# ScalarE's scaled rows in front of its one-hot rows, in the finishing steps of a graph network kernel

**Trace summary.** How to read it: one execution, slowest core, us unless ns; L and a number is a source line. 1 busy time by engine, 2 the same in 40 slices (tenths; PEclk the granted TensorE clock), 3 DMA queues, 4 the chain that set the end, 5 groups by cost and what they waited for, 6 DMA issues and landing times.

```text
span 1772.9 us, 26852 instructions
## 1 busy us (share of the span) xinstructions
PE 1572.4 (89%) x8883; PEld 1271.5 (72%) x8883; DVE 1135.5 (64%) x2523; ACT 820.7 (46%) x1896; POOL 999.4 (56%) x1057
## 2 busy tenths in 40 slices
PE   5999999998889999989999987898899886788896
PEld 3778877787667778767887765777777775466664
DVE  6899999997345566645556553655555453478786
ACT  2235445454364434434434564545554553355452
POOL 3023444343777667766667776766667665456520
PEclk8999999999899899999999988999899898799998
DMA  6023222222345555555565475555555554566552
GB/s 192 12 72 127 87 89 88 87 88 83 116 128 173 160 159 172 178 171 153 165 183 179 145 222 175 175 173 181 171 180 179 179 173 138 149 205 209 190 169 73
DMA packets 88682, 263.63 MB, mean 149 GB/s; under 512 B 18555, under 2 KB 20603, under 8 KB 88546
## 3 DMA queue, kind: packets, MB, share of 16 engines
q1 hardware_dynamic: 47490, 149.05, 24.9%
q0 software_dynamic: 41056, 112.88, 22.9%
HBM read 210.64 MB, written 44.90 MB: 144 GB/s over the span
## 4 chain that ended last, share of the span: by engine, by line
PE 38%; DMA 25%; DVE 17%; ACT 8%; issue 6%; POOL 4%; SPq 1%; DVEq 0%; POOLq 0%; ACTq 0%
DMA sb_step<-y_rows 9%; DMA z_rows<-sb_step 6%; DVE sb_weights L1546 6%; DMA sb_step<-sb_acc 4%; DMA sb_step<-x_t 4%; PE bank L1007 4%; PE bank L973 3%; PE bank L975 3%; PE bank L974 3%; ACT sb_weights L1357 3%; PE bank L1075 2%; PE bank L1076 2%; PE bank L1077 2%; DVE sb_step L1727 2%; PE turn_bank L935 1%
## 5 line engine op out<-in xcount | busy, mean ns | idle before, releaser
L671 POOL DMA_INDIRECT sb_weights<-hidden_rows,sb_weights x830 | 827.3, 997 | 391.2 <-issue 220.0
L1357 ACT ACTIVATE sb_weights<-sb_const,sb_weights 128x125 f16<-128x125 f16 x880 | 266.5, 390 | 62.6 <-PE turn_bank L937 62.6
L1853 DVE TENSOR_TENSOR sb_acc<-sb_acc,turn_bank 125x257 f32 x220 | 92.3, 420 | 147.1 <-PE turn_bank L937 138.5
L1853 DVE TENSOR_TENSOR sb_acc<-sb_acc,bank 125x257 f32 x220 | 92.2, 419 | 120.4 <-PE bank L937 109.0
L1546 DVE TENSOR_TENSOR sb_weights<-sb_weights 128x512 f32<-128x512 f32 (+3 forms) x256 | 164.3, 683 | 3.6
L1275 ACT ACTIVATE sb_step<-sb_step 125x256 f32<-125x256 f32 x100 | 49.0, 504 | 212.0 <-DVE sb_step L1719 211.3
L638 POOL TENSOR_SCALAR sb_const<-sb_const 125x2 f32<-125x2 f32 x25 | 9.9, 397 | 239.6 <-ACT sb_step L1259 239.6
L776 PE MATMUL bank<-sb_w_parts,sb_x_high 128*125 128x512 f32 (+1 forms) x400 | 140.0, 350 | 0.0
L777 PE MATMUL bank<-sb_w_parts,sb_x_high 128*125 128x512 f32 (+1 forms) x400 | 135.5, 339 | 0.0
L778 PE MATMUL bank<-sb_w_parts,sb_x_low 128*125 128x512 f32 (+1 forms) x400 | 135.5, 339 | 0.0
L1361 ACT ACTIVATE sb_weights<-sb_weights,sb_const 128x1000 f16<-128x1000 f16 x110 | 124.2, 1129 | 3.6
(11 more groups left out here) (364 smaller groups left out, 4338.5 us busy)
## 6 DMA issues: line engine op xcount, KB each, us to landing
sb_step<-x SPq DMA_DIRECT2D x63, 500.0 KB
sb_step<-x_t SPq DMA_DIRECT2D x50, 500.0 KB, 6.1
sb_weights<-hidden_rows,sb_weights POOLq DMA_INDIRECT x830, 4.5
y_rows<-sb_step SPq DMA_DIRECT2D x25, 500.0 KB
sb_step<-y_rows SPq DMA_DIRECT2D x25, 500.0 KB
z_rows<-sb_step SPq DMA_DIRECT2D x25, 500.0 KB
sb_step<-z_rows SPq DMA_DIRECT2D x13, 504.0 KB
out<-sb_step SPq DMA_DIRECT2D x13, 500.0 KB
```

What stands on the lines that cost most here:

```text
L671: pool.indirect_dma_start(out=ring[:, r % RING * 2 + h, 0:HID], out_offset=None, in_=table, in_offset=bass.IndirectOffsetOnAxis(ap=row_of[ ...
L1357: mm = act.activation(hit[q % 2][:, i, :], iota_h[:, :], ACT.Abs, bias=less_lane[:, q * BP + i // 2, i % 2:i % 2 + 1])
L1853: dve.tensor_tensor(dst, dst, (BE, BH)[n % 2][0:P, 0:RW], ALU.add).then_inc(g_add, 1)
```

**Timings so far.**

| | before |
|---|---|
| time, median of 3 runs | 1771.27 us (1769.41 to 1774.01) |
| profiled execution, its own time | 1775.46 us |
| its span | 1772.9 us |
| PE busy | 1572.4 us, 89% |
| DVE busy | 1135.5 us, 64% |
| ACT busy | 820.7 us, 46% |
| POOL busy | 999.4 us, 56% |
| L1439, all 50 activations | 1531.3 to 1756.9 us, each 754 to 782 ns |

**Computes.**

```python
xn = _layernorm(x, axis=-1)
x = x + _L0_gnn_ref(xn, edge_index, W1, b1, W2, b2) + _L0_mix_ref(xn[None], ...)[0]
x = x + _L0_ffn_ref(_layernorm(x, axis=-1)[None], fc1_w, fc1_b, fc2_w, fc2_b)[0]

def _L0_gnn_ref(x, edge_index, W1, b1, W2, b2):
    h = jax.nn.relu(x @ W1 + b1) @ W2 + b2
    row, col = (edge_index[0], edge_index[1])
    agg = jax.ops.segment_sum(h[col], row, num_segments=h.shape[0])
    return h + agg

def _L0_ffn_ref(x, fc1_w, fc1_b, fc2_w, fc2_b):
    b, f, c = x.shape
    ll, lh, hl, hh = _haar_dwt2(x)
    ll_up = _interp_linear_last(ll, c)
    h = jax.nn.gelu(jnp.einsum('bfc,hc->bfh', ll_up, fc1_w) + fc1_b, approximate=False)
    ll_new = jnp.einsum('bfh,oh->bfo', h, fc2_w) + fc2_b
    return _haar_idwt2(ll_new, lh, hl, hh)
```

**Change tried.** In each finishing step ScalarE comes to the scaled rows of the next step directly behind the copy of the degrees, and to the one-hot rows behind them. Only ScalarE's list changes; the number of instructions, their sizes and the semaphores stay as they are.

```diff
@@ -1485,9 +1485,9 @@
                 tail_gelus(steps[b])
                 if b + 3 < STEPS:
                     copy_degrees(steps[b + 3])
-                hits_until(ahead + sum(counts[0:2]))
                 if b + 1 < STEPS:
                     scaled_rows(steps[b + 1])
+                hits_until(ahead + sum(counts[0:2]))
```

**After the run.** Change in run time: +0.67%.

The changed kernel takes 1783.34 us in the median of 10 runs (1774.28 to 1789.67), against 1771.13 us before (10 runs, 1768.29 to 1774.01). The ratio is 1.0067, 95% interval 1.0047 to 1.0086: slower by 12 us. The profiled execution has a span of 1784.5 us, with PE busy 1577.6 us, DVE 1135.0 us, ACT 822.3 us and POOL 997.0 us; the count of instructions is the same.

The account below looks back on a forecast made before the run. In-order TensorE was taken to be held by ScalarE in eleven finishing steps: the wait for scaled rows becomes a slightly longer wait for the copy, 9 - 6 = +3 us, partly absorbed by later waits, giving 1774 us, range 1767 to 1782.

Parts of the forecast that it names:

- 0.58 for no change: Whole kernel: chance 0.58 of a time within 0.3% of before; faster by more 0.12, slower by more 0.30.
- 9 - 6 = +3 us: Finishing stage, eleven batch steps: 9 us longer wait for the copy less 6 us regained before fc1; later waits may absorb part.
- TensorE's wait for the scaled rows goes: Eleven finishing steps: TensorE's idle time for ScalarE's scaled rows, 12.6 us in all, 1.1 us a step, is taken away.
- delays the copy by some 9 us in sum: ScalarE's list: idle time for VectorE's average row, 1.35 us without a batch, moves ahead of the batch; 9 us over eleven steps.
- 0.55 of the 0.76 us between copy and fc1 come back: Ahead of fc1: the first x1 product now runs in the wait, returning 0.55 us a step, eleven times 6 us.
- Later waits for sums absorb a part: Later in each step: TensorE's waits for sums may absorb part of the +3 us; no size given.
- The strongest way to the faster side: Batch steps: VectorE's average row is mostly ready, the copy isn't delayed, fc1 starts 0.6 us earlier in each; about 1765 us.

**Why the prediction was wrong.**

The prediction was 1774 us (1767 to 1782), with 0.58 for no change; measured were 1783.34 us, 12 us slower.

**The main cause of the outcome is TensorE's clock.** Moving the scaled rows ahead of the batch of one-hot rows turned ten waits of TensorE of 0.93 to 1.45 us into eleven of 1.16 to 2.60 us, and at five of them the granted clock fell from 2.4 to 1.2 GHz for some microseconds: the product that opens x1 then took 1.88 us in place of 1.02. With a useless product put into those waits, and nothing else altered, the waits stayed at 20.6 us in sum (11.1 us idle and the rest the product), the clock at 1.00, and the kernel took 1773.96 us (ratio to before 1.0007, interval 0.9986 to 1.0029, against 1.0067, interval 1.0047 to 1.0086, without it). The same product in the waits of the kernel before changed nothing (1772.37 us, ratio 0.9997). In the traces of the changed kernel with and without it 10.4 us of 19 steps hang on this. The clock over the whole span, known of every execution, agrees: 0.946 in mean for the changed kernel, 0.954 for the one with its waits filled. The step of the prediction that failed is the sum itself, "9 - 6 = +3 us": it took every product of TensorE as equally long whatever the wait in front of it, and so had no term for the clock.

The 12.23 us by which these 19 steps grew split into 10.37 us for the clock and 3.77 us for the order at full clock, less 1.91 us: by so much the 19 steps of the kernel before, which had one fall of the clock itself, were shorter with its waits filled.

- *TensorE's wait for the scaled rows goes, and ScalarE's copy of the transposed averages, which the product fc1 needs, becomes the new wait.* Right: 11.8 of the 12.6 us of waiting for the scaled rows went (0.8 us lay at the start of the stage, ahead of any batch, and stayed, so that only ten of the eleven waits belonged to batches), and fc1 waits 20.5 us for the copy in eleven steps.
- *ScalarE's idle time for VectorE's average row, no longer under the batch, delays the copy by some 9 us in sum.* Right in kind, too small: these idle times sum to 13.8 us in the changed kernel, and to about 13 us with the waits filled and the clock at 1.00.
- *0.55 of the 0.76 us between copy and fc1 come back, since the opening product now runs in the wait.* Slightly too small: fc1 starts 0.05 us after the copy, so 0.71 us came back, eleven times 7.8 us.
- *Later waits for sums absorb a part.* Right: between the same steps they went from 5.6 us to 1.1 us.
- *So +3 us.* As the cost of the order at full clock this comes out, at 3.8 us between the traces of the two kernels with filled waits, but partly by luck. The idle time was 4 us larger than forecast; 1.8 us more came back in front of fc1, and the waits for sums, to which the forecast gave no size, took 2.3 us (3.1 to 0.8 us between these two traces). It wasn't the cost of the change.
- *The strongest way to the faster side: fc1 starts 0.6 us earlier in each batch step, 1765 us.* It didn't occur. And where the batch was moved the other way, behind the GELUs, so that neither wait was left, the kernel took 1771.3 us, as TensorE then waited 18.9 us for the fetched sums.

The profile before had a sign of it. In the windows view from fc1 to fc1, two steps with a batch, of which the second holds a wait of 2.29 us for fetched sums:

```profile
core 0: us, PE busy (x) PEld busy (x) DVE busy (x) ACT busy (x) POOL busy (x), PEclk, DMA share, GB/s
1641.69:1651.37 9.68, 8.30 (x46) 6.08 (x44) 7.38 (x20) 6.50 (x16) 5.00 (x6) 1.00 0.57 194
...
1659.82:1672.24 12.42, 10.07 (x46) 7.24 (x45) 8.26 (x21) 6.58 (x16) 5.05 (x6) 0.86 0.56 190
```

The second has a granted clock of 0.86, where the steps beside it have 1.00, and TensorE was busy 10.07 us in it against 8.30 to 8.62 us in steps with as many groups and a batch. In the Trainium skill the page "TensorE: Matmul & The Clock Gate", section "A second HAM failure mode: psum-queue depth-cycling", tells of a kernel in which frequent short idle times of TensorE between groups of matmuls made its clock swing between the two levels. The traces here show such a swing too: 0.86 in the stretch from 1612.17 us, behind a wait of 1.92 us.

Not shown is how much of the 3.8 us is the useless product's other place in the order, and what decides at which of the waits of about 2 us the clock falls.

**What to carry to other kernels.**

An in-order engine's list has a slot for work that can run while another engine makes the next input; swap the long work out of that slot and the idle time in front of the input becomes bare, and all behind both comes later by it (13 us here, of which all but 3.8 us came back elsewhere). Price a longer wait of TensorE not only by its length: look in the windows view for what the granted clock did behind waits of that length, and if it may fall, fill the wait with a product whose result is thrown away, and compare. And before counting a wait as a gain, ask what is next in line: here 12 us of waits for ScalarE were backed by a fetch of sums whose data was used 4.5 us after its issue, and taking the waits away by another order of ScalarE's list gave nothing (1771.3 us).

**What the runs showed of the hardware that was not expected.**

The clock fell behind single waits of about 2 us in a stage where TensorE is busy most of the time: the step ahead of the first fall, 1601.77 to 1612.17 us, has 8.42 us busy of 10.40, or 81%. The length of the wait alone did not decide it. A wait of 1.92 us was once followed by a fall (at 1612.17) and once not (at 1593.21); one of 2.07 us was not, nor were two of 2.02 and 2.15 us in the kernel with the batch behind the GELUs. With ScalarE's wait for the average row put ahead of the batch in the old order, the clock fell at each of eleven waits of 1.94 to 3.39 us (mean 0.90 in the 19 steps, 1806.15 us). In the changed kernel one product of 0.86 us in each wait went with a clock of 1.00 at all eleven.
